# Attention value matmuls in runs of four steps, score tiles first in a step with a run; rebuilt opening; first tiles beside the value projection

## The edit

Value matmuls come in runs of four steps (values_run, six a round) in place of pairs (twelve a round), and in a step with a run the score tiles are issued ahead of it. The turned probabilities get five buffers a head in place of three. The query and key projections inside the loop move to other steps, and the second of four uses PSUM bank 2. Before the loop, the value projection, the first head's projections (two banks in turn) and the first 15 score tiles are interleaved in one loop over 16 token tiles, and the value weights are loaded early. In the opening x comes in four transfers, the weights are issued on ScalarE's queue, layer 0's modulation is computed from a separate small load of the condition vectors, and the second layer's modulation, the gates, the reciprocals and the taps move behind the point where they stood. Some preparation of the last stage moves from VectorE to GpSimd.

```diff
+    for h in range(2):
+        pt[h].append(wv[:, h * CH:(h + 1) * CH])
+        pt[h].append(take(CH))
+    PT = 5
...
-    PROJ_PLAN = {0: {3: 0}, 1: {3: 1, 5: 2, 6: 3}}
+    def first_tiles(t):
+        return [T for T in (2 * t - 16, 2 * t - 15) if 0 <= T < FIRST_TILES]
+    PROJ_PLAN = {0: {2: 0, 3: 1}, 1: {3: 2, 6: 3}}
+    def turned_wait(k, s):
+        return 2 if step0[k] + s < 4 else 1
...
-        sp.dma_start(x_tok, x_dram).then_inc(sem("x_loaded"), 16)
+        for c in range(NC):
+            sp.dma_start(x_tok[:, 4 * c:4 * c + 4, :], x_dram[:, 4 * c:4 * c + 4, :]).then_inc(sem(f"x_loaded{c}"), 16)
+        for dst, src in cond_loads:
+            sp.dma_start(dst, src, allow_slow_non_contiguous=True).then_inc(sem("cond_loaded"), 16)
+        sp.dma_start(wmod[:, 0, :], a["L0_wmod"]).then_inc(sem("wmod0_loaded"), 16)
+        sp.dma_start(conv_raw, a["L0_attn_conv_w"].rearrange("o i k -> o (i k)")).then_inc(sem("conv_loaded"), 16)
         sp.wait_ge(sem("rows_cleared"), 1)
-        for dst, src in first_loads:
-            sp.dma_start(dst, src).then_inc(sem("weights_loaded"), 16)
+        for dst, src in row_loads:
+            sp.dma_start(dst, src).then_inc(sem("rows_loaded"), 16)
+        for dst, src in last_loads:
+            sp.dma_start(dst, src).then_inc(sem("last_loaded"), 16)
...
-        sp.wait_ge(sem("norm_out"), nth(5) + NC)
...
+        tables("silu_and_others")
+        act.wait_ge(sem("rows_cleared"), 1)
+        for dst, src in weight_loads:
+            act.dma_start(dst, src).then_inc(sem("weights_loaded"), 16)
+        act.wait_ge(sem("cond_loaded"), 32)
+        A(small[:, 32:36], small[:, 36:40], ACT.Silu).then_inc(sem("c_silu"), 1)
         tables(LOG_EXP)
         norm(0)
-        tables("silu_and_others")
+        for w in (0, 2):
+            act.wait_ge(sem("w_turned"), w + 1)
+            A(wt[:, 4 * w:4 * w + 4, :], bank[4 + w].rearrange("p (s f) -> p s f", s=4), ACT.Copy).then_inc(sem("w_copied_act"), 1)
+        norm(1)
         act.wait_ge(sem("cols_ready"), 1)
-        for layer in range(2):
-            o = ci[f"L{layer}_c"]
-            last = A(small[:, 32 + 2 * layer:34 + 2 * layer], col[:, o:o + 2], ACT.Silu)
-        last.then_inc(sem("c_silu"), 1)
-        A(small[:, 5:6], small[:, 4:5], ACT.Tanh, scale=0.5).then_inc(sem("shared_w"), 1)
-        tables(LOG_EXP)
-        for n in range(1, 4):
...
+        A(small[:, 5:6], small[:, 4:5], ACT.Tanh, scale=0.5).then_inc(sem("shared_w"), 1)
...
-        act.wait_ge(sem("v_copied_dve"), NT)
         act.sem_inc(sem("ptA_copied"), 1)
         act.sem_inc(sem("ot_ready"), 1)
-        for n in range(8):
-            proj_hi(0, n, n // 4)
-        for T in range(FIRST_TILES):
+        act.wait_ge(sem("norm_out"), nth(5) + NC)
+        for t in range(NT):
+            act.wait_ge(sem("v_done"), 2 * t + 1)
+            A(v_all[:, t, 0:CH], bank[4 + (2 * t) % 3], ACT.Copy).then_inc(sem("v_copied_act"), 1)
+            if t < 8:
+                proj_hi(0, t, t // 4, bank[7 if t % 2 else 3])
+            if t:
+                for T in first_tiles(t - 1):
+                    exp_tile(0, T // 8, T % 8)
+        for T in first_tiles(NT - 1):
             exp_tile(0, T // 8, T % 8)
...
-                    act.wait_ge(sem("av_done"), E_ + 1)
-                    A(pt[0][(step0[k] + s) % 3][:, lo:CH], bank[4][:, lo:CH], ACT.Copy).then_inc(sem("ptA_copied"), 1)
-                    ready = tiles_before(gg, k, s, first, last)
-                    for ng, nk, i, _ in ready[:1]:
+                    act.wait_ge(sem("av_done"), E_ + turned_wait(k, s))
+                    A(pt[0][(step0[k] + s) % PT][:, lo:CH], bank[4][:, lo:CH], ACT.Copy).then_inc(sem("ptA_copied"), 1)
+                    for ng, nk, i, _ in tiles_before(gg, k, s, first, last):
                         exp_tile(ng, nk, i)
                     if s == 0 and not (first and k == 0):
-                        act.wait_ge(sem("av_done"), 3 + E_)
+                        act.wait_ge(sem("av_done"), PT + E_)
                         out_copy(4 * gg + k - 1)
-                    for ng, nk, i, _ in ready[1:]:
-                        exp_tile(ng, nk, i)
                     n = proj_at(k, s, last)
-                    if n is not None:
+                    if n is not None and c == 1:
                         proj_hi(gg + 1, n, k // 2)
+                    if n is not None and c == 0 and s == 3:
+                        proj_hi(gg + 1, n - 1, k // 2)
+                        proj_hi(gg + 1, n, k // 2, bank[2])
...
-        dve.wait_ge(sem("counts_ready"), 1)
-        link(V.reciprocal(recip, recip))
-        for w in range(W_SLOTS // 4):
+        dve.wait_ge(sem("mod_done"), 1)
+        after(V.tensor_copy(mod[:, 0, :, :], bank[7][:, 0:12].rearrange("p (k b) -> p k b", k=6)), "mod_read", 1)
+        for k in (CA, CB):
+            link(V.tensor_scalar(mod[:, 0, k, :], mod[:, 0, k, :], 1.0, None, ALU.add))
+        norm_tail(0)
+        def copy_weights(w, count):
             dve.wait_ge(sem("w_turned"), w + 1)
-            after(V.tensor_copy(wt[:, 4 * w:4 * w + 4, :], bank[4 + w % 4].rearrange("p (s f) -> p s f", s=4)), "w_copied", w + 1)
+            after(V.tensor_copy(wt[:, 4 * w:4 * w + 4, :], bank[4 + w % 4].rearrange("p (s f) -> p s f", s=4)), "w_copied_dve", count)
+        for count, w in enumerate((1, 3, 4, 5, 6)):
+            copy_weights(w, count + 1)
         after(V.tensor_copy(col[:, :], wt[:, W_VEC, :]), "cols_ready", 1)
...
+        norm_tail(1)
...
+        dve.wait_ge(sem("mod_done"), 2)
+        V.tensor_tensor(small[:, 6:7], bank[4][:, 12:13], vec("L0_ffn_pw_b"), ALU.add)
+        after(V.tensor_copy(mod[:, 1, :, :], bank[4][:, 0:12].rearrange("p (k b) -> p k b", k=6)), "mod_read", 2)
+        for k in (CA, CB):
+            link(V.tensor_scalar(mod[:, 1, k, :], mod[:, 1, k, :], 1.0, None, ALU.add))
+        shift_gates(0)
+        shift_gates(1)
+        dve.wait_ge(sem("counts_ready"), 1)
         for c in range(NC):
             dve.wait_ge(sem("conv_done"), c + 1)
             V.scalar_tensor_tensor(ch(H0, c), bank[c], vec("L0_attn_conv_b"), ch(H0, c), ALU.add, ALU.add).then_inc(sem("conv_added"), 1)
+            if c < 3:
+                part = recip[:, (0, 342, 683, S)[c]:(0, 342, 683, S)[c + 1]]
+                link(V.reciprocal(part, part))
...
-        for n in range(8):
-            proj_lo(0, n, n // 4)
-        for T in range(FIRST_TILES):
-            bias_tile(0, T // 8, T % 8, T)
-            if T >= 2:
-                row_inverse(T - 2, (T - 2) // 8, (T - 2) % 8)
+        for t in range(NT):
+            dve.wait_ge(sem("v_done"), 2 * t + 2)
+            V.tensor_copy(v_all[:, t, CH:2 * CH], bank[4 + (2 * t + 1) % 3]).then_inc(sem("v_copied_dve"), 1)
+            if t < 8:
+                proj_lo(0, t, t // 4, bank[7 if t % 2 else 3])
+            for T in first_tiles(t):
+                bias_tile(0, T // 8, T % 8, T)
+                if T >= 2:
+                    row_inverse(T - 2, (T - 2) // 8, (T - 2) % 8)
...
-        norm(0)
-        pe.wait_ge(sem("consts_ready"), 1)
-        pe.wait_ge(sem("norm_log"), NC)
-        for w in range(W_SLOTS // 4):
-            if w >= 4:
-                pe.wait_ge(sem("w_copied"), w - 3)
+        def modulation(layer, b):
+            for k in range(6):
+                last = MM(bank[b][:, 2 * k:2 * k + 2], wmod[:, layer, k * P:(k + 1) * P], small[:, 32 + 2 * layer:34 + 2 * layer], start=True, stop=True)
+            return last
+        def turn_weights(w):
             for i in range(4):
                 last = nc.tensor.transpose(bank[4 + w % 4][:, i * P:(i + 1) * P], wr[:, 4 * w + i, :], ident)
             last.then_inc(sem("w_turned"), 1)
+        norm_center(0)
         pe.wait_ge(sem("c_silu"), 1)
-        pe.wait_ge(sem("w_copied"), W_SLOTS // 4)
-        for layer in range(2):
-            for k in range(6):
-                o = 12 * layer + 2 * k
-                MM(bank[5][:, o:o + 2], wmod[:, layer, k * P:(k + 1) * P], small[:, 32 + 2 * layer:34 + 2 * layer], start=True, stop=True)
-        MM(bank[5][:, 24:25], wt[:, W_PW, :], vec("L0_ffn_dw_bias"), start=True, stop=True).then_inc(sem("mod_done"), 1)
-        pe.wait_ge(sem("mod_read"), 1)
-        norm(1)
+        pe.wait_ge(sem("wmod0_loaded"), 16)
+        modulation(0, 7).then_inc(sem("mod_done"), 1)
+        for c in range(NC):
+            if c == 3:
+                pe.wait_ge(sem("mod_read"), 1)
+            norm_var(0, c)
+        pe.wait_ge(sem("weights_loaded"), 16 * len(weight_loads))
+        for w in range(4):
+            pe.wait_ge(sem("norm_log"), w + 1)
+            turn_weights(w)
+        norm_center(1)
+        pe.wait_ge(sem("w_copied_act"), 2)
+        pe.wait_ge(sem("consts_ready"), 1)
+        for w in range(4, 7):
+            if w == 5:
+                pe.wait_ge(sem("w_copied_dve"), 1)
+            if w == 6:
+                pe.wait_ge(sem("rows_loaded"), 16 * len(row_loads))
```

(143 more changed lines are left out.)

59 lines of the change are left out of this document (20 added, 39 removed), and 3 rows, old and new, of the table VECTORS.

## The program it belongs to

```python
# layer 1 attention: 16 kv heads, 2 query heads per kv head, head_dim 64, W_qkv (128, 4096), W_out (2048, 128)
q, k, v = split(h @ W_qkv)              # 32 query heads, 16 key and value heads
scores = q @ k.T (scaled) + slope[head] * distance   # causal, by head its own slope
out = softmax(scores) @ v
x = x + gate * (out @ W_out)
# the start of every layer
mod = silu(c) @ wmod                    # six vectors of shift, scale and gate for each batch row
h = layernorm(x) * (1 + scale) + shift
```

## The kernel as it stood

| what | before |
|---|---|
| median of 3 executions | 1714.1 us |
| the profiled execution, its time | 1710.97 us |
| its span in the profile | 1709.2 us |
| TensorE (PE) busy | 1569.9 us (92%) |
| VectorE (DVE) busy | 1103.0 us (65%) |
| ScalarE (ACT) busy | 990.2 us (58%) |
| GpSimd (POOL) busy | 427.7 us (25%) |
| share of PE in the chain that ended last | 77% |

### One profiled run, no edit

How to read it: one execution, slowest core, us unless ns; L and a number is a source line. 1 busy time by engine, 2 the same in 40 slices (tenths; PEclk the granted TensorE clock), 3 DMA queues, 4 the chain that set the end, 5 groups by cost and what they waited for, 6 DMA issues and landing times.

```text
span 1709.2 us, 26173 instructions
## 1 busy us (share of the span) xinstructions
PE 1569.9 (92%) x7190; PEld 894.3 (52%) x7190; DVE 1103.0 (65%) x2472; ACT 990.2 (58%) x2063; POOL 427.7 (25%) x632
## 2 busy tenths in 40 slices
PE   5878877799999999999999999999999979999994
PEld 4334322466666666666666666666666534344442
DVE  4644843577677777777777777777776555665545
ACT  2334542567666666666766666666666444654443
POOL 2000000243433433433433443443443300000000
PEclk7979987799999999999999999999999989999997
DMA  3000000000000000000000000000000100000000
GB/s 84 0 1 0 0 13 12 4 7 18 12 6 11 17 6 11 17 6 11 17 6 11 10 13 11 9 14 11 6 17 8 48 1 1 0 0 0 1 0 25
DMA packets 53953, 18.99 MB, mean 11 GB/s; under 512 B 43308, under 2 KB 52888, under 8 KB 53912
## 3 DMA queue, kind: packets, MB, share of 16 engines
q1 hardware_dynamic: 53912, 18.49, 4.2%
HBM read 9.04 MB, written 1.05 MB: 6 GB/s over the span
## 4 chain that ended last, share of the span: by engine, by line
PE 77%; DVE 11%; ACT 5%; issue 4%; SPq 1%; DVEq 0%; DMA 0%; POOL 0%; ACTq 0%; POOLq 0%
PE bank L1196 16%; PE bank L1183 12%; PE scores_ps L1157 10%; PE scores_ps L1158 8%; PE bank L1146 7%; PE scores_ps L1295 4%; PE bank L1271 3%; PE bank L1295 3%; PE scores_ps L1140 2%; ACT AR L538 2%; PE bank L1204 2%; DVE AR L850 2%; PE scores_ps L1099 1%; SPq L305 1%; PE scores_ps L1019 1%
## 5 line engine op out<-in xcount | busy, mean ns | idle before, releaser
L415 POOL TENSOR_SCALAR AR<-AR,rowinv 128x640 f32<-128x640 f32 (+7 forms) x512 | 375.5, 745 | 654.8 <-DVE rowinv L857 654.7
L850 DVE CUSTOM_DVE_ANT_0 AR<-scores_ps,AR 128x640 f32<-128x640 f32 (+7 forms) x512 | 371.6, 755 | 146.2 <-PE scores_ps L1158 135.9
L538 ACT ACTIVATE AR<-AR,negmax 128x640 f32<-128x640 f32 (+7 forms) x512 | 392.4, 769 | 15.8 <-DVE negmax L850 14.8
L1183 PEld LDWEIGHTS bank<-consts,AR 128*128 128x128 f32 x2304 | 264.4, 141 | 153.9 <-issue 95.9
L1183 PE MATMUL bank<-consts,AR 128*128 128x128 f32 x2304 | 326.8, 276 | 12.2 <-DVE AR L883 9.4
L562 ACT ACTIVATE AR<-bank 128x512 f32<-128x512 f32 (+3 forms) x384 | 187.1, 487 | 235.4 <-PE bank L1183 233.9
L1196 PE MATMUL bank<-AR,v_head 128*64 128x512 f32 (+3 forms) x1536 | 290.1, 498 | 0.0
L883 DVE COPY AR<-bank 128x512 f32<-128x512 f32 (+3 forms) x384 | 211.3, 550 | 103.4 <-PE bank L1183 102.4
L1157 PE MATMUL scores_ps<-k_hi,qA 128*128 128x512 f32 (+3 forms) x384 | 153.2, 399 | 10.0 <-DVE negmax L850 8.5
L1196 PEld LDWEIGHTS bank<-AR,v_head 128*64 128x64 f32 x1536 | 93.2, 136 | 114.5 <-issue 95.3
L1157 PE MATMUL scores_ps<-k_hi,qB 128*128 128x512 f32 (+3 forms) x384 | 142.4, 371 | 0.5 <-DVE negmax L850 0.3
(11 more groups left out here) (258 smaller groups left out, 1949.6 us busy)
## 6 DMA issues: line engine op xcount, KB each, us to landing
v_head<-AR SPq DMA_DIRECT2D x32, 256.0 KB, 2.9
wq<-in_L_attn_W_qkv SPq DMA_DIRECT2D x16, 64.0 KB, 1.8
wk<-in_L_attn_W_qkv SPq DMA_DIRECT2D x32, 32.0 KB, 1.8
wo<-in_L_attn_W_out SPq DMA_DIRECT2D x16, 64.0 KB, 1.8
out<-AR SPq DMA_DIRECT2D x4, 256.0 KB, 2.9
AR<-in_L_wmod SPq DMA_DIRECT2D x2, 384.0 KB
AR<-in_L_ffn_expert_w SPq DMA_DIRECT2D x1, 768.0 KB
AR<-in_L_ffn_expert_w SPq DMA_DIRECT2D x1, 512.0 KB
```

Source lines behind the costliest of these rows:

```text
L415: g.tensor_scalar(probs[c][j][h], probs[c][j][h], rowinv[:, 8 * c + i:8 * c + i + 1], 1.0, ALU.mult, ALU.mult).then_inc(sem("probs_ready"), 1)
L538: A(probs[c][j][h], biased[i % 2][:, 0:width[c][j]], ACT.Exp, scale=-1.0, bias=negmax[:, 8 * c + i:8 * c + i + 1], accum_out=rowsum[:, 8 * ...
L850: V.tensor_tensor_reduce(out=biased[i % 2][:, 0:n], in0=sp_[:, 0:n], in1=bias_tab[h][:, S - n:S], scale=-HEAD ** -0.5, scalar=3e38, op0=AL ...
L1183: t = nc.tensor.transpose(bank[4 + h][:, j * P:(j + 1) * P], probs[c][j][h][:, s * P:(s + 1) * P], ident)
```

## On the chip

Change in run time: +5.8%.

| | before | after |
|---|---|---|
| median | 1713.0 us | 1812.0 us |
| ratio, 95% interval | | 1.058 (1.055 to 1.061) |
| profiled span | 1709.2 us | 1809.6 us |
| ahead of the first loop step | 327.5 us | 272.2 us |
| loop, first turn to last output projection | 1034.4 us, 64.7 a round | 1195.9 us, 74.7 a round |

The kernel became 99 us slower. By the two traces the part ahead of the loop is 55.3 us shorter, the part behind it 5.8 us shorter, and the loop 161.5 us longer: 161.5 - 55.3 - 5.8 = 100.4 us, the difference of the spans.

The account below looks back on a forecast made before the run. The prediction took the loop to be bound by TensorE's issue. Gains of 20 (opening), 36 (ahead of the loop), 8 (loop) and 2 us (late preparation) sum to 66 us, so 1714 becomes 1648 us, range 1622 to 1674.

Parts of the forecast that it names:

- The opening: Before conv: loads split over two queues, modulation and weight turns between norm steps; conv near 30 us, a gain of 20 us.
- Ahead of the loop: Value projection, first projections and tiles merged: 84.8 us becomes about 48 us with stalls, a gain of 36 us.
- Late preparation: Preparation of the last stage, moved from VectorE to GpSimd: a gain of 2 us.
- The loop: The 16 rounds, bound by TensorE's issue: fewer switches less waits for VectorE, a net gain of 8 us.
- fewer switches: In the loop: six fewer a round at about 0.15 us each, times 16, give 14 us.
- some waits for VectorE in steps 5 to 7 of a long head: In the loop: these steps lose matmuls that gave VectorE time for wide tiles; TensorE may wait, some 6 us lost.
- The rival way to a slower end: In the loop: TensorE waits for VectorE and ScalarE about 4 us more a round; near 1725 us, chance of slower 0.03.

## Looking back

### Why the prediction was wrong

- **The opening: right.** The forecast was that splitting the loads over two queues and laying weight turns and modulation between norm steps gains 20 us up to the causal convolution (conv); conv starts at 32.2 us and not at 50.2, so 18 us. TensorE's granted clock is 1.00 in all of it; before, it was 0.92 up to 25.5 us and 0.67 from there to conv.
- **Ahead of the loop: right.** The forecast was 36 us from one merged stretch of 48 us for value projection, first projections and first tiles; it takes 47.6 us and not 84.8, so 37 us. TensorE is busy 46.2 us of it, where the forecast had 42.5 us of work and the rest as stalls.
- **Late preparation: right in sign, low in size.** The forecast was 2 us, the traces show 5.8 us behind the loop. With everything outside the loop changed and the loop as before, the kernel took 1647.8 us against 1712.5. That this is the 1648 us forecast for the whole change is chance: the parts outside the loop gained more than their 58 us, and the 8 us of the loop are not in it.
- **The loop: wrong, and this step alone turned the sign.** The forecast was a net gain of 8 us: 14 us from fewer switches between value matmuls and others, less some waits for VectorE in steps 5 to 7 of a long head (the blocks of 8 steps, two of four in a round). The measured loop is 161.5 us longer (1034.4 to 1195.9 us). The gain of fewer switches exists: the value matmuls are busy 290.1 us in pairs and 268.9 us in runs of four at full clock, 0.22 us for each of 96 switches, and over all of TensorE's work in the loop 14 us are left (1016.3 to 1002.2), which is the forecast 14. The forecast took 0.15 us a switch from a pair of 0.80 us; the pair it pointed to took 0.87 us, which gives 0.23. It also read 63 us as a round; that was the length of the stretch it looked at, and a round took 64.7 us, which changes nothing in its sum. The wait for VectorE's work on the tiles, forecast as a loss of some 6 us, grew from 7.7 to 20.2 us. **The step that failed is that the sum had no term for the move of the query projections, which the diff shows.** The main cause of the measured time is that the second query projection goes into PSUM bank 2, a bank of the odd score tiles, in the last step ahead of such a tile, and that "score tiles first" puts the tile ahead of the value matmuls that could have filled the time. Two copies by ScalarE and two subtractions by VectorE for each of two projections must pass before the bank is free: TensorE waits 3.0 us, 30 times, 89.8 us in the trace, and the value matmuls that follow run in part at half clock, 40 us more for the same work (309.0 against 268.9 us). With the projections alone put back to their old steps and bank the kernel took 1672.8 us and not 1812.0. With the projections kept and only the run of values put ahead of that tile it took 1690.1 us. With the new projections but pairs of values ahead of the tiles it took 1710.5 us, the wait being 2.0 us.
- **The rival way to a slower end: right in sign, under half in size, and its reason wrong.** It had runs of up to 3.4 us starve VectorE and ScalarE for about 4 us a round, and 1725 us; its own terms (64 us lost, less 6, against 58 gained) add up to no change, 1714 us. The real loss is about 10 us a round, and most of it lies at one tile of each long head where TensorE waits for a bank, not for tiles it sent too late. What runs of four and the order cost beside that is 25 us (1672.8 against 1647.8, the loop as before with the new opening). About 13 us of it lie in the first step of a round: there ScalarE waited 3.04 us for a buffer still to be read by the run behind the score tile, since five buffers don't divide 24 steps, and with the projections back and the values put first in that one step the kernel took 1659.7 us. How much of the 13 us is the buffer and how much the order was not measured apart. The other 12 us are idle time of TensorE, 42.5 us in that kernel's loop against 19.3 us in the old loop, less 13 us that it is busy less; no run tests their cause.

The Trainium skill, "PSUM — Partial Sum Buffer", section "PSUM bank collisions raise a hardware error", asks for semaphores by bank and partition quadrant and not by address. The code of the changed kernel agrees with it: a score tile that writes 128 of the 512 columns of bank 2 waits until the whole bank has been read, and the trace shows its matmul starting at 812.59 us, behind the last subtraction, which ran 0.69 us from 811.84 us. No run here shows what happens without that wait.

### What to carry to other kernels

When a change borrows a buffer of another pipeline, follow its whole chain, from the write to the last reader, and ask what the owner's next use is and what stands behind that use in the same in-order engine. Put work that is ready ahead of work that waits, not behind it: here one such swap was worth 122 us (1812.0 to 1690.1). It is no rule for every step: with the projections back, values ahead of the tiles in all steps took 1675.1 us, and in the first step of a round alone 1659.7 us. Where the buffer's number starts anew each round and the number of buffers doesn't divide the steps of a round, the ring is shorter at the seam (here four in place of five), so cost it there.

### What was not expected of the hardware

- The clock made the waits nearly half as dear again. After one wait of 3.0 us TensorE's granted clock was 0.50 for the next 5 us, and a run of value matmuls that takes 2.37 us took 4.54 us; 40 us were added to the value matmuls in all, beside 89.8 us of waits.
- The clock did not fall behind every wait, and shorter waits were not free of it. The granted clock in the 6 us behind the wait was below 1.00 in 25 of 30 cases in the changed kernel (waits of 3.0 us), in 7 of 30 with pairs of values ahead of the tile (waits of 2.0 us), and in none of 30 with the run of four ahead of it (waits of 0.5 us). With pairs, the value matmuls were busy 290.1 us as in the old loop, but they stand ahead of the wait there; all of TensorE's work in the loop took 1025.4 us, 9 us more than in the old loop (1016.3).
- Joining value matmuls into runs of four took 21 us off their busy time (290.1 to 268.9 us with 96 fewer joints, 0.22 us each) and 14 us off all of TensorE's in the loop (1016.3 to 1002.2), and yet no loop with runs was faster than the one with pairs.
